# Column-tiled router logits, an eight-place weight ring, scatter to token rows and a stacked embedding in a two-layer language-model tower

### What does this kernel compute?

```python
# tokens: 179 columns from a table, 77 from projected spectra, interpolated over time
word_embeds = emb_table[input_ids]
mag, T = _stft_mag(one_hot(input_ids), window)
stft_feat = transpose(_linear_interp_last(feat, L))
x = concatenate([word_embeds, stft_feat @ proj_w.T + proj_b], axis=-1)
# layer 0: differential attention, then top-1 of 32 experts beside a shared expert
logits = norm(x) @ gate_w                      # 256 -> 32
top, e = top_k(logits, 1)
routed = swiglu(norm(x) * sigmoid(top), experts[e])   # 256 -> 512 -> 256
x = x + swiglu(norm(x), shared) + routed
# layer 1: attention over 204 rows for each head, chosen by a router, then top-2 of 16 experts
x = x + sparse_attention(norm(x), sigmoid_router(norm(x)))
x = x + top2_of_16_experts(norm(x))            # 256 -> 128 -> 256, with a capacity
```

### What does the change do?

The embedding stacks the table and the projected frames into one tile of 74 rows per sequence, filled up with zeros, and the one-hot and interpolation weights into another, so that one matmul makes a tile; the copies out of PSUM alternate between ScalarE and VectorE. The router logits are made transposed, in four column tiles of 32 experts with 128 moving columns each, copied, and turned back. The ring of gate-up weights has eight places, of which six are filled during the scatter and two behind it; the down weights are loaded afresh for each of the 96 tiles. Every sorted row carries its token row number as a 257th value, by which the routed stage scatters its result to token order, and the next stage reads that with plain loads of a whole sequence. In the top-2 stage the first tiles go ahead of the router's first turn, the identity matrix is taken over from the stage before, and some work of the router and of the final sums is placed earlier.

```diff
@@ -70,12 +70,11 @@
         squares = m.sb("squares", [V, 2, PER, C2])
         mag = m.sb("mag", [V, FREQS, NBT])
         proj_w = m.sb("proj_w", [V, FREQS, D_STFT])
-        emb = m.sb("emb", [V, D_EMB])
+        ROWS_IN = V + FRAMES + 1
         pf = m.sb("pf", [HALF, 2, D_STFT])
-        pfb = m.sb("pfb", [FRAMES + 1, B, D_STFT])
-        interp = m.sb("interp", [FRAMES + 1, T])
+        table = m.sb("table", [ROWS_IN, B, D])
         ids_row = m.sb("ids_row", [V, 2, T], I32)
-        onehot = m.sb("onehot", [V, 2, T])
+        mix = m.sb("mix", [ROWS_IN, 2, T])
         spec = m.ps("spec", [V, 2, 512])
...
+            for k in range(2):
+                sp.dma_start(mix[V:ROWS_IN, k, :], A["interp"][:, :]).then_inc(interp_in, 16)
+            sp.wait_ge(table_set, 1)
+            sp.dma_start(table[0:V, :, 0:D_EMB], A["emb"][:, :].unsqueeze(1).to_broadcast([V, B, D_EMB])).then_inc(bias_in, 16)
+            sp.dma_start(table[V + FRAMES:ROWS_IN, :, D_EMB:D], A["proj_b"][:, :].unsqueeze(1).to_broadcast([1, B, D_STFT])).then_inc(bias_in, 16)
             sp.wait_ge(pf_ready, 2)
             sp.dma_start(S["frames"].rearrange("(g p) j -> p g j", g=2), pf[:, :, :]).then_inc(pf_out, 16)
             sp.wait_ge(pf_out, 16)
-            sp.dma_start(pfb[0:FRAMES, :, :], S["frames"].rearrange("(b t) j -> t b j", t=FRAMES)).then_inc(pf_back, 16)
+            sp.dma_start(table[V:V + FRAMES, :, D_EMB:D], S["frames"].rearrange("(b t) j -> t b j", t=FRAMES)).then_inc(pf_back, 16)
...
+        @block.gpsimd
+        def _(pool):
+            nc.gpsimd.memset(table[:, :, :], 0.0).then_inc(table_set, 1)
...
+            def mark_tokens(j, k):
+                dve.wait_ge(ids_in[k], j * 16 + 16)
+
+                dve.wait_ge(tok_ready, j * 8 + k * 4 + 4)
+                nc.vector.tensor_scalar(mix[0:V, k, :], ids_row[:, k, :], part_id[:, 0:1], None, ALU.is_equal
+                                        ).then_inc(onehot_ready, 1)
+
+            def take_tokens(j, k):
+                for q in range(1, TPB, 2):
+                    dve.wait_ge(tok_ready, j * 8 + k * 4 + q + 9)
+                    nc.vector.tensor_copy(H[:, bass.ds(j * 8 + k * 4 + q, 1), :].squeeze(1), tok[:, q, 0:D]).then_inc(tok_read, 1)
+
+            mark_tokens(0, 0)
+            mark_tokens(0, 1)
+            with dve.Fori(0, PAIRS - 1) as j:
                 for k in range(2):
-                    dve.wait_ge(ids_in[k], j * 16 + 16)
-
-                    dve.wait_ge(tok_ready, j * 8 + k * 4 + 4)
-                    nc.vector.tensor_scalar(onehot[:, k, :], ids_row[:, k, :], part_id[:, 0:1], None, ALU.is_equal
-                                            ).then_inc(onehot_ready, 1)
+                    take_tokens(j, k)
+                    mark_tokens(j + 1, k)
+            for k in range(2):
+                take_tokens(PAIRS - 1, k)
...
-                    for q in range(TPB):
+                    for q in range(0, TPB, 2):
...
-            pe.sem_inc(tok_copied, 4)
+            pe.sem_inc(tok_copied, 2)
+            pe.sem_inc(tok_read, 2)
             with pe.Fori(0, PAIRS) as j:
                 for k in range(2):
                     pe.wait_ge(onehot_ready, j * 2 + k + 3)
                     for q in range(TPB):
-                        pe.wait_ge(tok_copied, j * 8 + k * 4 + q + 1)
-                        nc.tensor.matmul(tok[:, q, 0:D_EMB], onehot[:, k, q * P:(q + 1) * P], emb[:, :],
-                                         start=True, stop=True)
-                        nc.tensor.matmul(tok[:, q, D_EMB:D], interp[:, q * P:(q + 1) * P],
-                                         pfb[:, bass.ds(j * 2 + k, 1), :].squeeze(1),
-                                         start=True, stop=True).then_inc(tok_ready, 1)
+                        pe.wait_ge(tok_read if q % 2 else tok_copied, j * 4 + k * 2 + q // 2 + 1)
+                        nc.tensor.matmul(tok[:, q, 0:D], mix[:, k, q * P:(q + 1) * P],
+                                         table[:, bass.ds(j * 2 + k, 1), :].squeeze(1), start=True, stop=True).then_inc(tok_ready, 1)
...
@@ -656,7 +672,7 @@
             mm.then_inc(s["h_turned"], 1)
 
         def down(n, k, q, i):
-            w = down_of(pe, place(pe, n, q, i))
+            w = down_of(pe, n, q, i)
             pe.wait_ge(s["hT_ready"], n + 1)
             for c in range(NI):
                 mm = nc.tensor.matmul(pD[k][:, 0:D], hT[:, k, c, :], w(c), start=c == 0, stop=c == NI - 1)
...
@@ -784,7 +800,8 @@
 
 E1, I1 = 32, 512
 SORT_TILES = 96
-RING = 4
+RING = 8
+NO_ROW = 4 * TILES * P
...
-        wgu = flat(0, 32).rearrange("p (r c i) -> p r c i", r=RING, c=2)
-        wd = flat(32, 48).rearrange("p (r j d) -> p r j d", r=RING, d=D)
-        xt, o = rows[:, 48:52, :], rows[:, 52:56, :]
-        gu_in, wd_in = m.sem("gu_in"), m.sem("wd_in")
+        wgu = flat(0, 64).rearrange("p (r c i) -> p r c i", r=RING, c=2)
+        gu_in, wd_in = m.sem("gu_in"), [m.sem(f"wd_in{k}") for k in range(4)]
...
+        lgT = m.sb("lgT", [P, P])
         lg, mx, mi = m.sb("lg", [P, TPB, E1]), m.sb("mx", [P, TPB, 8]), m.sb("mi", [P, TPB, 8], U32)
         top, top_i = m.sb("top", [P, TILES]), m.sb("top_i", [P, TILES])
-        scaled_rows = m.sb("scaled_rows", [P, XR, D])
+        scaled_rows, row_number = m.sb("scaled_rows", [P, XR, D + 1]), m.sb("row_number", [P, TILES])
...
-            sp.wait_ge(scaled, 48)
+                sp.dma_start(v[g], zeros[:, :].unsqueeze(1).to_broadcast([P, 8, D + 1])).then_inc(zeroed, 16)
+
+            sp.wait_ge(scaled, 96)
             sp.wait_ge(x_turned, x_number["F", 11, 1] + 1)
-            for e in range(RING):
+            for e in range(6):
                 sp.dma_start(next_gu[:, e, :, :], A["ro_gu"][e]).then_inc(gu_in, 16)
-            sp.wait_ge(scaled, TILES)
+            sp.wait_ge(scaled, 2 * TILES)
             sp.wait_ge(x_turned, x_number["F", B - 1, 1] + 1)
+            for e in range(6, RING):
+                sp.dma_start(next_gu[:, e, :, :], A["ro_gu"][e]).then_inc(gu_in, 16)
             for k in range(XR):
                 sp.wait_ge(scattered[k], 16 * (TILES // XR))
-            xv = S["sorted_x"].rearrange("(n p) d -> n p d", p=P)
-            for k in range(4):
-                sp.dma_start(next_x[:, k, :], xv[k]).then_inc(x_in[k], 16)
...
-                pool.wait_ge(scaled, t + 1)
+                pool.wait_ge(scaled, 2 * t + 2)
                 nc.gpsimd.indirect_dma_start(S["sorted_x"], bass.IndirectOffsetOnAxis(ap=slot[:, t:t + 1], axis=0),
                                              scaled_rows[:, t % XR, :], None).then_inc(scattered[t % XR], 16)
-            for e in range(RING):
-                nc.gpsimd.dma_start(next_down[:, e, :, :], A["ro_down"][e]).then_inc(wd_in, 16)
             for k in range(XR):
                 pool.wait_ge(scattered[k], 16 * (TILES // XR))
-            pool.wait_ge(wd_in, 16 * RING)
...
             def logits(b):
+
                 pe.wait_ge(x_copied, x_number["R", b, 1] + 1)
                 if b:
                     pe.wait_ge(lg_read, b)
-                for t in range(TPB):
-                    for c in range(2):
-                        mm = nc.tensor.matmul(pL[:, t * E1:(t + 1) * E1], xr_T[:, c, t * P:(t + 1) * P], wr[:, c, :], start=c == 0, stop=c == 1)
-                mm.then_inc(lg_full, 1)
+                for c in range(2):
+                    for t in range(TPB):
+                        mm = nc.tensor.matmul(pL[t * E1:(t + 1) * E1, 0:P], wr[:, c, :], xr_T[:, c, t * P:(t + 1) * P], start=c == 0, stop=c == 1)
+                mm.then_inc(lgT_full, 1)
+
+            def turn_logits(b):
+                pe.wait_ge(lgT_copied, b + 1)
+                nc.tensor.transpose(pL[:, P:2 * P], lgT[:, :], ident[:, :]).then_inc(lg_full, 1)
...
+                if c % 2 == 0 and u and 2 * i + c // 2 < B:
+                    turn_logits(2 * i + c // 2)
...
+            def copy_logits(b):
+                act.wait_ge(lgT_full, b + 1)
+                if b:
+                    act.wait_ge(lg_full, b)
+                nc.scalar.activation(lgT[:, :], pL[:, 0:P], ACT.Copy).then_inc(lgT_copied, 1)
...
-                nc.scalar.activation(scaled_rows[:, t % XR, :], rows[:, t, :], ACT.Copy, scale=score[:, t:t + 1]).then_inc(scaled, 1)
+                nc.scalar.activation(scaled_rows[:, t % XR, 0:D], rows[:, t, :], ACT.Copy, scale=score[:, t:t + 1]).then_inc(scaled, 1)
+                nc.scalar.activation(scaled_rows[:, t % XR, D:D + 1], row_number[:, t:t + 1], ACT.Copy).then_inc(scaled, 1)
...
-        gu_go, wd_go = m.sem("gu_go"), m.sem("wd_go")
+        wd, xt, o = m.sb("wd", [P, 4, I1 // P, D]), m.sb("xt", [P, 4, D + 1]), m.sb("o", [P, 4, D])
+        gu_go = m.sem("gu_go")
         o_ready, o_out = m.sem("o_ready"), [m.sem(f"o_out{k}") for k in range(4)]
         xv = S["sorted_x"].rearrange("(n p) d -> n p d", p=P)
-        yv = S["sorted_y"].rearrange("(n p) d -> n p d", p=P)
```

(172 more changed lines are left out.)

50 lines of the change are left out of this document (24 added, 26 removed).

### What does the profiler show before the change?

The page is one execution under the profiler, slowest core; times in us unless marked ns, Lnnn a source line. Parts: engine busy times, 40 slices in busy tenths (PEclk is TensorE's granted clock), DMA queues, the critical chain, the costliest instruction groups (busy, mean ns, idle before and its releaser), DMA issues. The chain is left out here.

```text
span 3559.0 us, 60125 instructions
## 1 busy us (share of the span) xinstructions
PE 3119.9 (88%) x21796; PEld 1814.0 (51%) x21797; DVE 1868.2 (52%) x3747; ACT 1372.9 (39%) x2112; POOL 1192.9 (34%) x1199
## 2 busy tenths in 40 slices
PE   6947999999987999978999995479999999986795
PEld 6623444555444665645566662244444454443684
DVE  2035777777653545111111116668888888852343
ACT  2224555555542222312222224224454555443453
POOL 0047777787741001600000007201223324220575
PEclk9978999999998999989999997779999999976897
DMA  0000000000004000444433112600000000003496
GB/s 18 18 13 1 1 1 1 1 1 1 1 1 163 1 1 13 160 165 141 158 104 114 46 41 85 201 33 1 4 7 10 6 12 9 8 9 113 144 296 200
DMA packets 139934, 204.80 MB, mean 58 GB/s; under 512 B 21559, under 2 KB 118038, under 8 KB 135049
## 3 DMA queue, kind: packets, MB, share of 16 engines
q1 hardware_dynamic: 88457, 114.42, 9.6%
q0 software_dynamic: 23040, 56.40, 5.1%
q10 hardware_dynamic: 28224, 30.95, 2.6%
HBM read 119.59 MB, written 92.84 MB: 60 GB/s over the span
## 5 line engine op out<-in xcount | busy, mean ns | idle before, releaser
L482 ACT ACTIVATE dif_prob<-dif_score 128x2048 f32<-128x2048 f32 (+1 forms) x192 | 306.3, 1595 | 309.3 <-PE dif_score L554 309.3
L442 POOL TENSOR_TENSOR dif_rr<-dif_ss,dif_rms_half_neg 128x16 f32<-128x16 f32 x128 | 386.3, 3018 | 10.0
L2107 ACT ACTIVATE ma_prob<-ma_score 102x2048 f32<-102x2048 f32 x128 | 240.6, 1880 | 263.6 <-PE ma_score L1674 263.6
L363 DVE RECIPROCAL dif_rden<-dif_den 128x512 f32<-128x512 f32 x64 | 214.7, 3355 | 203.8 <-PE dif_den L568 203.7
L722 DVE TENSOR_TENSOR ro_hs<-ro_gs,ro_pU 128x512 f32<-128x512 f32 x96 | 66.0, 687 | 451.5 <-ACT ro_gs L692 451.5
L1858 DVE TENSOR_REDUCE ma_qtok<-ma_score 128x8 f32<-128x1632 f32 x128 | 237.7, 1857 | 58.7 <-PE ma_score L1665 58.5
L450 POOL TENSOR_SCALAR_AFFINE_SELECT dif_prob<-dif_prob 128x512 f32<-128x512 f32 x256 | 183.0, 729 | 241.1 <-ACT dif_prob L482 241.1
L568 PE MATMUL dif_o<-dif_prob,dif_v 128*32 128x512 f32 (+3 forms) x2048 | 195.5, 454 | 26.6 <-DVE dif_yh L365 21.7
L648 PE MATMUL ro_pG<-t_rows,ro_xT 128*128 x384 | 186.6, 609 | 27.8 <-DMA t_rows<-in_ro_gu_dram 27.8
L554 PE MATMUL dif_score<-dif_turned 16*128 16x512 f32 (+3 forms) x2048 | 195.8, 475 | 10.5 <-ACT dif_prob L482 8.0
L662 PE MATMUL ro_pD<-t_rows,ro_hT 128*128 x768 | 185.3, 385 | 13.4 <-DMA t_rows<-in_ro_down_dram 11.9
(11 more groups left out here) (352 smaller groups left out, 6207.9 us busy)
## 6 DMA issues: line engine op xcount, KB each, us to landing
t_rows<-in_ro_gu_dram SPq DMA_DIRECT2D x32, 1024.0 KB, 5.2
t_rows<-in_ro_down_dram POOLq DMA_DIRECT2D x32, 512.0 KB, 4.5
scratch_slots_x<-ma_zeros SPq DMA_DIRECT2D x16, 1024.0 KB, 10.8
se_xt<-scratch_slots_x SPq DMA_DIRECT2D x128, 128.0 KB, 4.4
scratch_slots_y<-se_o SPq DMA_DIRECT2D x128, 128.0 KB
scratch_sorted_x<-sh_zeros SPq DMA_DIRECT2D x12, 1024.0 KB, 10.5
scratch_sorted_y<-t_rows ACTq DMA_DIRECT2D x96, 128.0 KB, 1.7
t_rows<-scratch_sorted_x ACTq DMA_DIRECT2D x92, 128.0 KB, 2.1
```

Source lines behind the costliest of these rows:

```text
L363: nc.vector.reciprocal(rden[:, :], den[:, :]).then_inc(rden_ready, 1)
L442: nc.gpsimd.tensor_tensor(rr[:, c], ss[:, c], half_neg[:, :], ALU.pow).then_inc(rms_ready, 1)
L482: nc.scalar.activation(prob[:, s, :, 0:WIDTH[s]], score[:, :, 0:WIDTH[s]], ACT.Exp, scale=HD ** 0.5).then_inc(exp_done, 1)
L2107: nc.scalar.activation(prob[0:HALF_KEEP, kc, :, :], score[0:HALF_KEEP, :, :], ACT.Exp, scale=HD ** -0.5).then_inc(exp_done, 1)
```

### How fast was the old version?

| what | before |
| --- | --- |
| time, median of 3 runs | 3558.44 us (3554.74 to 3561.48) |
| the profiled execution's own time | 3560.64 us |
| its span | 3559.0 us |
| TensorE matmul (PE) busy | 3119.9 us, 88% of the span |
| VectorE (DVE) busy | 1868.2 us, 52% |
| ScalarE (ACT) busy | 1372.9 us, 39% |
| GpSimd (POOL) busy | 1192.9 us, 34% |
| mean granted TensorE clock | 0.936 of full speed |
| moved by DMA | 204.80 MB, 58 GB/s over the span |

### What was expected?

The prediction took TensorE to bound every stage the change touches. Its terms, 38 + 12 + 27 + 12 + 4 = 93 us off 3558, gave 3465 us, range 3415 to 3510 us.

### Did it help?

Faster: a run takes 3.3% less time than it did.

| what | before | after |
| --- | --- | --- |
| time, median of 3 runs | 3558.44 us | 3441.13 us (3435.45 to 3443.61) |
| ratio after / before | | 0.9668, 95% interval 0.9644 to 0.9692 |
| the profiled execution's own time | 3560.64 us | 3435.45 us |
| its span | 3559.0 us | 3433.8 us |
| mean granted TensorE clock | 0.936 | 0.944 |

What follows compares the result with a forecast made beforehand.

Steps and rivals of the forecast that it cites:

- Routed experts: Routed stage: eight places filled ahead remove most of 27.8 and 11.9 us weight waits, less 8 us charged; net 27 us saved.
- The rival: Routed stage: down weights loaded 96 times and indirect scatters cost 1.5 us per tile, 144 us, about 3609 us; slower: 0.05.
- Embedding: Token embedding: one matmul of 256 columns per tile instead of two, over 64 tiles; 38 us saved.
- the lower case: Token embedding: a 256-column matmul costs about 1.09 us on a line through the two old ones; 28 us saved.
- the higher case: Token embedding: 256 columns at the pace of the shared expert's down matmul, 0.47 us; 67 us saved.
- Logits: Router logits: 32.0 us of TensorE cut to a third, plus 16 turns and some copy waits; 12 us saved.
- Second router: Second router's stage: GpSimd's gathers leave the path, a plain load replaces them, against 30.8 us row waits; 12 us saved.
- Top-2 stage: Top-2 experts' stage: reordering of its work; 4 us saved.

### Why was the prediction right, and which terms were wrong?

The forecast of 3465 us, 93 us off, lay on the right side; 3441 us were measured, 117 us off. The main cause is that two stages in which TensorE stood or crept lost that time: the routed experts 48.0 us and the token embedding 42.7 us, then the top-2 stage 15.5 us and the stretch with the shared expert 14.1 us. One stage that was to gain, the second router, gained nothing: it took 3.9 us longer in the profiled execution.

**Routed experts: 27 us forecast, 48.0 us measured. The term was mis-sized.** The forecast took the waits for weights, 27.8 + 11.9 us before, let most of them go, and charged 8 us for first rows and down weights that are now loaded behind the barrier. All the waits went, and what came for them was one wait of 4.6 us for the first rows, where 3.2 us had stood before. So the charge was 1.4 us and not 8. Nor did the waits all stand at the start of the stage, as the forecast had it: 19.0 us of them did, and 20.8 us came 144 to 191 us into it. With four places instead of eight the stage took 609.5 us and TensorE waited 34.7 us for gate-up weights; with eight places of which four were filled ahead, 591.1 us and 18.1 us; with eight filled ahead, 570.1 us and none. So filling ahead paid 21.0 us and the depth 18.4 us; of the other 8.6 us no run isolates the cause, but the 11.9 us of waits for down weights, which now come by tile, are gone in the trace. What the forecast left out is what a stall leaves behind. The whole stretch before and after (columns: us, busy us of PE, PEld, DVE, ACT, POOL with the number of instructions, then granted TensorE clock, DMA share, GB/s):

```profile
1519.50:2137.60 618.10, 572.48 (x2114) 356.18 (x2112) 107.73 (x195) 141.16 (x288) 15.06 (x28) 0.96 0.32 111
1462.70:2032.80 570.10, 562.08 (x2113) 350.93 (x2112) 115.71 (x291) 151.49 (x288) 151.03 (x191) 0.99 0.51 170
```

TensorE stood idle 37.6 us less, and the same matmuls kept it busy 10.4 us less, at a granted clock of 0.99 instead of 0.96. Before, the clock in the two stretches right behind the 10.0 and 8.95 us waits was:

```profile
1533.00:1536.00 3.00, 2.34 (x3) 1.17 (x4) 0.00 (x0) 0.00 (x0) 0.00 (x0) 0.50 0.77 236
1550.00:1554.00 4.00, 3.17 (x4) 1.52 (x5) 0.00 (x0) 0.00 (x0) 0.00 (x0) 0.50 0.82 273
```

0.50 is the lower of TensorE's two levels, 1.2 GHz, so the first matmuls behind each wait ran at the lower clock. The Trainium skill, TensorE: Matmul & The Clock Gate, Part 1, says that half rate is the engine's resting state, which activity releases; these rows agree, with the clock low behind each idle time.

**The rival, 96 loads of down weights and 96 scatters holding up each tile by 1.5 us, did not come.** After the first rows, TensorE shows no wait for either in the stage, though the core moved 30 MB more; the loads landed in 3.6 us, at the median, and a tile takes 5.8 us.

**Embedding: 38 us forecast, 42.7 us measured; the direction was right, the argument not.** The 38 us were picked between two cases, 28 and 67 us, so that they came near is luck. The 28 us of the lower case were drawn on a line through two matmuls, 0.63 us for 77 columns and 0.89 us for 179, as if only the columns counted. With two matmuls again, of 179 and 77 columns but both over the stacked 74 rows, a tile took 1.03 us, against 1.52 us before and 0.86 us with one. So about 32 us came from stacking, by which every matmul has the same rows and the same weights, and 11 us from the second matmul saved. Before, the weights alternated between 64 and 10 rows, and a tile's loads came in separate pairs:

```profile
99.72 0.50 PEld L192 LDWEIGHTS tok_tok<-tok_pfb,tok_interp 10*128 10x128 f32 x2 [0.40 <-issue]
100.36 0.50 PEld L190 LDWEIGHTS tok_tok<-tok_emb,tok_onehot 64*128 64x128 f32 x2
101.25 0.50 PEld L192 LDWEIGHTS tok_tok<-tok_pfb,tok_interp 10*128 10x128 f32 x2 [0.40 <-issue]
```

The Trainium skill, TensorEngine Tiling (Array Packing), Key Properties, says that a change of tiling mode drains TensorE, and lists modes of 64 and of 32 rows. The 1.52 us of the alternation and the 1.03 us without it would fit that; no run here shows that these matmuls change the mode, or separates that from the number of rows itself.

The 67 us of the higher case took the 0.47 us for 256 columns from a stage that runs at full clock. The embedding ran at the lower level, before and after: in both traces its weight loads last about 0.3 us, and the record of the granted clock begins, at full clock, only behind it, at 193.8 and 152.7 us. With the stacked rows padded by zeros from 74 to 128, the clock rose 6 us into the loop, a tile took 0.49 us, and the embedding ended another 23.6 us earlier. That makes 66 us in all. So the step between the two cases was the clock, which the forecast did not have in its sum.

**Logits: 12 us forecast, 14.1 us measured for the stretch that holds them.** The logits held TensorE for 32.0 us, and with four column tiles and the turn for 15.3 us; the wait for the new copy that was priced in was 0.9 us. No run puts the old logits back alone, so the trace suggests, but does not prove, that the stretch's gain is theirs.

**Second router: 12 us forecast, a loss of 3.9 us measured. Here the mechanism was wrong.** The step was that GpSimd's gathers stood in the path. They filled GpSimd, but the pace was set by the chain through the other engines, in which TensorE waits in turn for VectorE's normalised rows and for ScalarE: 13.7 us each in the window below before, 12.9 and 14.5 us after. One window of the loop before (2160 to 2257 us), then of after (2060 to 2156 us):

```profile
2160.00:2257.00 97.00, 72.47 (x212) 28.70 (x213) 64.30 (x256) 61.65 (x87) 69.54 (x81) 0.86 0.26 75
```

```profile
2060.00:2156.00 96.00, 71.20 (x212) 28.70 (x213) 61.65 (x214) 61.64 (x87) 16.92 (x28) 0.87 0.24 71
```

GpSimd's busy time fell from 69.54 to 16.92 us, and 212 matmul instructions took 96 us instead of 97. In the six other kernels measured with this code the loop, from the first to the last matmul of the router's scores, took 87.0 to 90.1 us; in the changed kernel it took 90.9 us, and before 91.7 us. So relieving GpSimd paid 1 to 5 us. The plain loads also saved 3 us at the start: from the first transfer to the first turn it is 10.3 us instead of 13.4. All this was spent again at the barrier ahead of the stage: GpSimd used to end its routed work long before TensorE (its drain of 4.98 us began at 1954.8 us), and now it issues the last scatter behind the last tile, waits for it, and drains for 7.09 us. The next stage's first transfer comes 11.6 us behind VectorE's last copy of the stage before, where it had been 3.2 us. With the last four scatters left out, the drain was still 6.76 us, so their lateness is not its cause; that kernel gained 3 us at this barrier, the landing of the last scatter. In the five other kernels with all scatters the whole stretch took 121.9 to 124.4 us, against 121.9 us before, so the loss of 3.9 us is the most that was seen.

**Top-2 stage: 4 us forecast, 15.5 us measured. The size was wrong because the start of the stage had not been read.** Before, VectorE stood 13.0 us behind one constant, and TensorE's first work 20.7 us behind VectorE. SyncE loaded that constant while ScalarE's queue brought in 6 MB of weights: it took 10.8 us to land, where the identity matrix of the same size, issued 2.5 us earlier, took 2.0 us. The two waits:

```profile
3256.01 0.23 DVE L2565 CAST se_strict<-se_strict_f 128x128 bf16<-128x128 f32 x1 [13.01 <-DMA se_strict_f<-in_strict_dram]
...
PE se_pR L2311 <- DVE se_xs L781: 20.7, 1, 20.7
```

With this stage alone put back as it was, the first expert matmul came 13.0 us later again, and VectorE waited 12.0 us for that constant. The whole stretch was only 8.8 us longer, since 4 us were made good later in the stage; where the other 6.7 of the 15.5 us come from, no run shows.

### What carries over to other kernels?

Read the first 40 us of every stage apart: a ring that holds too little, or a constant loaded beside the weights, can stop TensorE there (19.0 and 20.7 us here), and a stall is paid again at the low clock. Before an engine is relieved, see whether its idle partners would have used the time: a busy share of 72% was no bottleneck here. And look at which engine arrives last at a barrier, since work moved to GpSimd can be hidden in the stage and still close it late.

### What was not expected of the hardware?

- GpSimd's drain at the end of a stage is longer where it issued transfers: 1.12 us with none, 5.29 us with 64 scatters, 7.09 us with 96 scatters and 96 loads, and 0.33 us less with four scatters fewer. What sets its length is open: 28 loads drained in 4.98 us, and 96 scatters without loads in 7.89 us.
- The embedding with 74 rows ran at the lower clock level for all of its 55 us, though its timeline shows TensorE without an idle time in the loop, with weight loads of 338 ns and 0.86 us for a tile; padded with zero rows to 128, the same matmuls had loads of 190 ns at the median and took 0.49 us a tile. A window ahead of the first record of the clock shows 1.00 whatever the level, so the 1.00 of the loop of the kernel after, which ends at 132.5 us with the record beginning at 152.7 us, is no reading; the length of the weight loads tells the level there. Which property of the padded matmuls raises the clock was not tested.
